# A scan round with all score products and sums on VectorE, TensorE's slot first in a five-part tile, and two changes of order

**Profiler page.** How to read it: one execution, slowest core, us unless ns; L and a number is a source line. 1 busy time by engine, 2 the same in 40 slices (tenths; PEclk the granted TensorE clock), 3 DMA queues, 4 the chain that set the end, 5 groups by cost and what they waited for, 6 DMA issues and landing times. The chain is left out here.

```text
span 3300.9 us, 58140 instructions
## 1 busy us (share of the span) xinstructions
PE 2815.0 (85%) x11920; PEld 2128.4 (64%) x11920; DVE 2972.7 (90%) x3609; ACT 2753.6 (83%) x15215; POOL 1960.3 (59%) x813
## 2 busy tenths in 40 slices
PE   6996888888888888888898988898988889888877
PEld 5884666666666666666665666666666666666656
DVE  4776999999999999999999999999999999999942
ACT  1223999999999999999898999999998989999961
POOL 0002666766666666666666666666666666666643
PEclk9998999999999999999898999999999989999989
DMA  5553334342434343333434343333333343333326
GB/s 157 156 156 78 106 91 123 91 132 82 125 92 116 104 109 105 104 107 87 124 86 125 90 115 108 100 113 98 107 97 112 93 119 95 109 109 99 106 80 236
DMA packets 129328, 366.56 MB, mean 111 GB/s; under 512 B 19760, under 2 KB 24128, under 8 KB 129088
## 3 DMA queue, kind: packets, MB, share of 16 engines
q1 hardware_dynamic: 123968, 347.17, 37.1%
q10 hardware_dynamic: 5120, 17.30, 1.3%
HBM read 216.02 MB, written 148.37 MB: 110 GB/s over the span
## 5 line engine op out<-in xcount | busy, mean ns | idle before, releaser
L692 POOL TENSOR_TENSOR r_rms<-ms,neg_half 128x16 f32<-128x16 f32 x192 | 680.6, 3545 | 590.9 <-ACT z_sq L886 583.7
L804 PE MATMUL ps<-exp_xt,up_t 128*128 128x512 f32 x1152 | 623.0, 683 | 235.7 <-DVE hidden L1050 194.0
L893 ACT ACTIVATE z<-z,r_rms 128x64 f32<-128x64 f32 x3072 | 753.0, 338 | 5.6 <-POOL r_rms L692 5.6
L886 ACT ACTIVATE z_sq<-z 128x65 bf16<-128x65 f32 x3072 | 740.6, 252 | 0.0
L782 PE MATMUL ps<-w_scan,both_t 128*128 128x256 f32 x3072 | 703.7, 383 | 0.7 <-ACT both_t L858 0.7
L1014 DVE TENSOR_TENSOR prod<-ps,s_exp 128x1536 f32<-128x1536 f32 x384 | 656.9, 1752 | 13.2 <-PE ps L782 7.2
L782 PEld LDWEIGHTS ps<-w_scan,both_t 128*128 128x128 f32 x3072 | 592.1, 193 | 84.7 <-ACT both_t L858 1.1
L886 ACT ACTIVATION_READ_ACCUMULATOR z_sq<-z 128x1 f32 x3072 | 599.7, 195 | 0.0
L804 PEld LDWEIGHTS ps<-exp_xt,up_t 128*128 128x128 f32 x1152 | 236.2, 216 | 537.6 <-DVE hidden L1050 258.6
L866 ACT ACTIVATE prod_act<-prod_act 128x64 f32<-128x64 f32 x2304 | 553.1, 248 | 10.7 <-DVE prod_act L947 10.7
L817 PE MATMUL ps<-down_t,hidden 128*128 128x256 f32 x2304 | 525.3, 380 | 0.0
(11 more groups left out here) (115 smaller groups left out, 3429.1 us busy)
## 6 DMA issues: line engine op xcount, KB each, us to landing
state<-X SPq DMA_DIRECT2D x404, 256.0 KB, 3.2
left<-state SPq DMA_DIRECT2D x384, 256.0 KB, 3.8
gate_all<-gate_dram SPq DMA_DIRECT2D x256, 256.0 KB, 4.2
xb<-in_L_attn_x_dram SPq DMA_DIRECT2D x16, 512.0 KB, 3.6
state<-ident_rows SPq DMA_DIRECT2D x16, 512.0 KB, 4.2
xnt_dram<-xn_t ACTq DMA_DIRECT2D x16, 512.0 KB, 3.6
exp_xt<-xnt_dram SPq DMA_DIRECT2D x16, 512.0 KB, 4.4
v_dram<-exp_x SPq DMA_DIRECT2D x16, 512.0 KB, 4.6
```

The lines of the kernel that those rows point to most:

```text
L692: pool.tensor_tensor(r_rms[u % 2][:, :], ms[u % 2][:, :], neg_half[:, :], ALU.pow).then_inc(rms_ready, 1)
L804: mm = pe.matmul(ps[H[e % 2]][:, :], up_t[:, e, k, :], exp_xt[:, k, :], start=(k == 0), stop=(k == KC - 1))
L886: ins = nc.scalar.activation(z_sq[:, j, :], z[u % 2][:, j, :], ACT.Square, scale=(1 + j % LANES) * HD ** -0.5, accum_out=ms[u % 2][:, j:j ...
L893: ins = nc.scalar.activation(z[u % 2][:, j, 0:HD], z[u % 2][:, j, 0:HD], ACT.Copy, scale=r_rms[u % 2][:, j:j + 1])
```

**Starting point.**

| | before |
|---|---|
| median of 3 runs | 3315.47 us (3305.52 to 3316.34) |
| profiled execution | 3302.74 us, span 3300.9 us |
| TensorE busy | 2815.0 us (85%) |
| VectorE busy | 2972.7 us (90%) |
| ScalarE busy | 2753.6 us (83%) |
| GpSimd busy | 1960.3 us (59%) |
| ScalarE, sums of score products | 553.1 us activations, 444.7 us accumulator reads |

**Reference program.**

```python
def _combine(left, right, W):
    q = left.reshape(B, T, LANES, hd)
    k = right.reshape(B, T, LANES, hd)
    v = ((left + right) @ W).reshape(B, T, LANES, hd)
    scores = jnp.einsum('btld,btmd->btlm', q, k) * hd ** (-0.5)
    att = jax.nn.softmax(scores, axis=-1)
    z = jnp.einsum('btlm,btmd->btld', att, v)
    denom = (1.0 + jnp.arange(LANES, dtype=z.dtype))[None, None, :, None]
    z = _rms_norm(z) / denom
    return left + z.reshape(B, T, C)

def _pscan2(x, W, identity):
    d = 1
    while d < T:
        ident = jnp.broadcast_to(identity.astype(x.dtype), (B, d, C))
        shifted = jnp.concatenate([ident, x[:, :-d]], axis=1)
        x = _combine(shifted, x, W)
        d *= 2
    return x
```

**Change tried.** The products and the sums of scores of all four tiles are one VectorE instruction each; ScalarE's sums, their tile and their semaphores are gone. The shared tile has five parts of 12 rows: the products take parts 1 to 4, the mix takes parts 0 to 3, and TensorE's tile is part 0. TensorE's turn of round u+4 comes ahead of the expert products; VectorE's sum of scores comes ahead of the sum of exponentials. The wait for TensorE's part of the round before stands ahead of both halves of the weighing.

```diff
@@ -49,7 +49,6 @@
 LEFTS = 6
 STORED_BACK = 8
 GATES = 8
-ACT_TILES = 1
 OUT_UNROLL = 4
 ROUTER_STEPS = 11
 
@@ -527,10 +526,9 @@
         left = [nb(f"left{j}", [P, G, C]) for j in range(LEFTS)]
 
         rel = nb("rel", [P, G, MD, HD])
-        prod_act = nb("prod_act", [P, ACT_TILES * LANES * MD, HD])
-
-        prod = nb("prod", [P, G * LANES * MD, HD])
-        mixed = prod[:, :, :].rearrange("p (t l m) d -> p t l (m d)", t=G, l=LANES)
+        shared_tile = nb("prod", [P, (G + 1) * LANES * MD, HD])
+        prod = shared_tile[:, LANES * MD:, :]
+        mixed = shared_tile[:, 0:G * LANES * MD, :].rearrange("p (t l m) d -> p t l (m d)", t=G, l=LANES)
         z = [nb(f"z{j}", [P, GL, HD + 1]) for j in range(2)]
         z_sq = scan.enter_context(nc.sbuf_tensor("z_sq", [P, GL, HD + 1], mybir.dt.bfloat16))
         score = [nb(f"score{j}", [P, GL, LANES]) for j in range(2)]
@@ -551,8 +549,8 @@
         left_free = sem("left_free")
         both_ready, both_turned, both_copied, v_ready, v_free = (sem(n) for n in (
             "both_ready", "both_turned", "both_copied", "v_ready", "v_free"))
-        prod_act_ready, prod_ready, score_act, score_raw, score_max, score_shifted, score_exp, exp_sum = (sem(n) for n in (
-            "prod_act_ready", "prod_ready", "score_act", "score_raw", "score_max", "score_shifted", "score_exp", "exp_sum"))
+        prod_ready, score_raw, score_max, score_shifted, score_exp, exp_sum = (sem(n) for n in (
+            "prod_ready", "score_raw", "score_max", "score_shifted", "score_exp", "exp_sum"))
         rel_ready, w_split, sum_inverted, share_ready, mixed_ready, eps_set = (sem(n) for n in (
             "rel_ready", "w_split", "sum_inverted", "share_ready", "mixed_ready", "eps_set"))
         pairs_ready, z_ready, z_pe_ready, z_pe_copied, sq_done, rms_ready, z_scaled = (sem(n) for n in (
@@ -564,10 +562,9 @@
             "up_ready", "hidden_ready", "gated_ready", "y_ready", "part_ready"))
         T_BANK, Z_BANK, V_BANKS, H, Y = 0, 1, (2, 3), (4, 5), (6, 7)
 
-        PE_TILE = G - 1
-        Z_DVE = PE_TILE * LANES
+        PE_TILE = 0
+        Z_DVE = (PE_TILE + 1) * LANES
         z_pe = ps[Z_BANK][:, 0:C].rearrange("p (l d) -> p l d", l=LANES)
-        DVE_ROWS = (G - ACT_TILES) * LANES
 
 
 
@@ -833,10 +830,10 @@
                         values(i, u + 2)
                     if u == 0:
                         token_values(i)
+                    if not last or u + 4 < UNROLL:
+                        turn(i, u + 4, 0)
                     for e in experts_of(u):
                         up(i, e)
-                    if not last or u + 4 < UNROLL:
-                        turn(i, u + 4, 0)
 
                 pe.sem_inc(both_turned, 2)
                 pe.wait_ge(w_split, 1)
@@ -858,15 +855,6 @@
                     nc.scalar.copy(both_t[u % 3][:, :, 2 * h * P:(2 * h + 2) * P],
                                    ps[T_BANK][:, :].rearrange("p (k t) -> p k t", k=KC)).then_inc(both_copied, 1)
 
-                def sum_scores(i, u):
-
-                    act.wait_ge(prod_act_ready, UNROLL * i + u + 1)
-                    for j in range(ACT_TILES * LANES * MD):
-                        o = prod_act[:, j, :]
-                        ins = nc.scalar.activation(o, o, ACT.Copy,
-                                                   accum_out=score[u % 2][:, DVE_ROWS + j // MD, 1 + j % MD:2 + j % MD])
-                    ins.then_inc(score_act, 1)
-
                 def exp(i, u):
                     act.wait_ge(score_shifted, UNROLL * i + u + 1)
                     nc.scalar.activation(s_exp[u % 2][:, :, :], s_exp[u % 2][:, :, :], ACT.Exp, scale=HD ** -0.5).then_inc(score_exp, 1)
@@ -878,10 +866,10 @@
                     wait_past(act, sq_done, n)
                     act.wait_ge(z_pe_ready, n + 1)
                     act.wait_ge(left_free, n + LEFTS - 1)
-                    nc.scalar.copy(z[u % 2][:, Z_DVE:GL, 0:HD], z_pe).then_inc(z_pe_copied, 1)
+                    nc.scalar.copy(z[u % 2][:, 0:Z_DVE, 0:HD], z_pe).then_inc(z_pe_copied, 1)
                     act.wait_ge(z_ready, n + 1)
-                    for j in range(GL):
-                        if j == Z_DVE:
+                    for j in (*range(Z_DVE, GL), *range(Z_DVE)):
+                        if j == 0:
                             act.wait_ge(z_pe_copied, n + 1)
                         ins = nc.scalar.activation(z_sq[:, j, :], z[u % 2][:, j, :], ACT.Square,
                                                    scale=(1 + j % LANES) * HD ** -0.5, accum_out=ms[u % 2][:, j:j + 1])
@@ -915,8 +903,6 @@
                         exp(i, u + 2)
                     if not last or u + 3 < UNROLL:
                         copy_turned(i, u + 3, 1)
-                    if not last or u + 3 < UNROLL:
-                        sum_scores(i, u + 3)
                     scale(i, u)
                     if u == 0:
                         copy_values(i)
@@ -932,7 +918,6 @@
                         square(0, 0)
                     copy_turned(0, u, 0)
                     copy_turned(0, u, 1)
-                    sum_scores(0, u)
                     if u < 2:
                         exp(0, u)
                 copy_turned(0, 3, 0)
@@ -940,40 +925,31 @@
 
             @block.vector
             def _(dve):
-                def products(o, first, count, u):
-
-                    q = left[u % LEFTS][:, first:first + count, :].rearrange("p t (l d) -> p t l d", l=LANES).unsqueeze(3)
-                    k = rel[:, first:first + count, :, :].unsqueeze(2)
-                    return nc.vector.tensor_tensor(o[:, 0:count * LANES * MD, :].rearrange("p (t l m) d -> p t l m d", t=count, l=LANES),
-                                                   q.broadcast_to([P, count, LANES, MD, HD]),
-                                                   k.broadcast_to([P, count, LANES, MD, HD]), ALU.mult)
-
-                def products_for_act(i, u):
+                def products(i, u, last=False):
+
                     n = UNROLL * i + u
                     dve.wait_ge(rel_ready, n + 1)
                     dve.wait_ge(left_loaded[u % LEFTS], 16 * BATCH * ((UNROLL // LEFTS) * i + u // LEFTS + 1))
-                    wait_past(dve, score_act, n)
-                    products(prod_act, G - ACT_TILES, ACT_TILES, u).then_inc(prod_act_ready, 1)
-
-                def products_for_dve(i, u, last=False):
-                    n = UNROLL * i + u
                     if u == 1 and isinstance(i, int) and not last:
                         dve.wait_ge(score_raw, n)
                     else:
                         wait_past(dve, z_ready, n - 1)
-                    products(prod, 0, G - ACT_TILES, u).then_inc(prod_ready, 1)
+                    q = left[u % LEFTS][:, :, :].rearrange("p t (l d) -> p t l d", l=LANES).unsqueeze(3)
+                    k = rel[:, :, :, :].unsqueeze(2)
+                    nc.vector.tensor_tensor(prod.rearrange("p (t l m) d -> p t l m d", t=G, l=LANES),
+                                            q.broadcast_to([P, G, LANES, MD, HD]),
+                                            k.broadcast_to([P, G, LANES, MD, HD]), ALU.mult).then_inc(prod_ready, 1)
 
                 def sum_scores(i, u):
                     n = UNROLL * i + u
                     dve.wait_ge(prod_ready, n + 1)
-                    nc.vector.tensor_reduce(score[u % 2][:, 0:DVE_ROWS, 1:LANES],
-                                            prod[:, 0:DVE_ROWS * MD, :].rearrange("p (a m) d -> p a m d", m=MD),
+                    nc.vector.tensor_reduce(score[u % 2][:, :, 1:LANES],
+                                            prod.rearrange("p (a m) d -> p a m d", m=MD),
                                             AX_X, ALU.add).then_inc(score_raw, 1)
 
                 def largest(i, u):
                     n = UNROLL * i + u
                     dve.wait_ge(score_raw, n + 1)
-                    dve.wait_ge(score_act, n + 1)
                     nc.vector.tensor_reduce(s_max[u % 2][:, :], score[u % 2][:, :, :], AX_X, ALU.max).then_inc(score_max, 1)
 
                 def shift(i, u):
@@ -1006,9 +982,8 @@
                         dve.wait_ge(score_raw, n + 2)
                     else:
                         dve.wait_ge(z_ready, n)
+                    wait_past(dve, z_pe_ready, n)
                     for h in range(2):
-                        if h == 1:
-                            wait_past(dve, z_pe_ready, n)
                         a = s_exp[u % 2][:, h * GL // 2:(h + 1) * GL // 2, 1:LANES].rearrange("p (t l) m -> p t l m", l=LANES).unsqueeze(4)
                         v = v_bank(h)[:, :, 1:LANES, :].unsqueeze(2)
                         ins = nc.vector.tensor_tensor(mixed[:, h * G // 2:(h + 1) * G // 2, :, :].rearrange("p t l (m d) -> p t l m d", m=MD),
@@ -1023,12 +998,12 @@
 
                     dve.wait_ge(mixed_ready, UNROLL * i + u + 1)
                     for h in range(2):
-                        t0, count = h * G // 2, min(G // 2, PE_TILE - h * G // 2)
```

(19 more changed lines are left out.)

**Forecast.** VectorE was taken to set the pace in the scan, busy 576 of 600 us. From 3315 us, 163 added, 88 (exponential wait) and 40 (GpSimd stalls) removed gave 3350 us, range 3300 to 3400 us.

**Outcome.** Run time went down by 1.6%.

The kernel after takes 3257.76 us (median of 4 runs, 3255.99 to 3258.54) against 3310.49 us of the kernel before on the same chip (3302.6 to 3316.34): ratio 0.9841, 95% interval 0.9816 to 0.9867. It is 1.6% faster. The profiled spans are 3254.2 and 3300.9 us.

What follows compares the result with a forecast made beforehand.

Steps and rivals of the forecast that it cites:

- the earlier turn: TensorE's turn ahead of the expert products: said to help TensorE, which VectorE hardly waits for; given no time.
- added work: On VectorE in the scan: longer sum of scores, one product instruction, direct step; +0.85 us a round, +163 us over 192 rounds.
- waiting for the exponential: VectorE's sum of exponentials waits 88 us in all for ScalarE's exponential; claimed to go nearly whole, -88 us.
- the stalls against GpSimd: VectorE's shares stand still until GpSimd's addition ends; of roughly 0.4 us a round 0.2 counted as gained, some 40 us.
- the sum of scores: On VectorE, grows from 2304 to 3072 elements at 1.06 ns an element: +0.81 us a round.
- The step from the products to their sum: On VectorE, the sum now follows its own products directly, losing an overlap of about 0.1 us a round.
- One product instruction instead of two: On VectorE, saves only the fixed part of an instruction, about 0.07 us once overlap is counted.
- the cover of the sum of scores: On VectorE, the sum of scores' 3.3 us gives ScalarE's exponential time to finish; part of the 88 us term.
- The forecast's own case for the other side: Nearly all VectorE stalls at shares and pairs and its idle time vanish: 3250 us at best, likelier 3295; faster 0.16.

**Why the prediction was wrong.**

The forecast was 3350 us, slower; the kernel measured 3257.76 us, faster. The main cause of the measured outcome is that the chain through ScalarE comes earlier, by the earlier turn on TensorE and by the loss of ScalarE's sums together. That gave VectorE back 158 us of standing still against GpSimd's additions and 86 us of waiting for the exponential, 244 us in all, against about 190 us of added work. The strongest single part is the earlier turn: put alone on the kernel before, it brought the time from 3310.06 to 3127.06 us, by 183 us and with no added work. Moving the products and sums to VectorE, with the slot and the tile that go with it, is the part that costs: with both changes of order but ScalarE's sums kept, the kernel took 3125.24 us, 132 us less than with the move. The gains overlap, so they do not add up: with only the turn put back behind the expert products, the kernel after took 3284.05 us, so that there the early turn is worth 26 us, and without it the kernel would still have been faster than before.

**The steps that failed: 40 us for the stalls against GpSimd, and nothing for the earlier turn.** The forecast was a sum: 163 us of added work, less 88 us of waiting for the exponential, less 40 us of stalls, and no term for the turn. Against the 88 us by which the change in time was missed (35 us slower was forecast, 53 us faster measured), the stalls are 118 us too small and the added work about 26 us too small.

**"The earlier turn helps TensorE, which VectorE hardly waits for."** The forecast gave it no time at all, since VectorE's direct wait for TensorE in the scan was 7 us. The wait went through two other engines. In one of the worst rounds of the kernel before, TensorE turned the next chunk only behind eight expert products, 6.5 us after its input was ready (2.60 us on average over all rounds); ScalarE, which works through its list in order, stood idle 3.54 us for the turned chunk, its exponential ended at 1522.06 us, and VectorE stood idle 3.19 us for it. With the turn alone moved, ScalarE's wait for the turn fell from 190.7 to 26.3 us, VectorE's wait for the exponential from 88.2 to 0.7 us, the shares from 110.5 to 49.7 us of busy time and the shift from 66.6 to 41.3.

**The added work: the sum of scores was sized right, the rest was not.** The sum of scores was forecast at +0.81 us a round and grew by 0.80 (2553 to 3353 ns between the two kernels that have both new orders and differ in the move alone), 154 us. The forecast's whole was +163 us; what came is about 190. A gap ahead of the products, which now follow the last instruction that writes z directly, costs 24 us and was not in the forecast. The step from the products to their sum, forecast at 0.1 us a round, costs 0.12, 23 us. One product instruction instead of two gave about 12 us back (3.45 to 3.39 us from its start to the next).

**The wait for the exponential: sized right.** It was forecast to go nearly whole and went (88.2 to 2.4 us). The forecast credited ScalarE's freed time and the cover of the sum of scores, and that reason holds: with the late turn and all sums on VectorE, 52.0 us of waiting stayed without the cover and 2.4 with it. It is one of two ways: with the turn alone, ScalarE keeping its 12 sums a round and the old order on VectorE, 0.7 us was left. So where the turn is early the cover is worth nothing, and the new order of the two sums costs 26 us (3231.94 us without it, 3257.76 with it), since the sum starts only after the products have ended; with the late turn it is worth 28 us (3311.75 to 3284.05), the 50 us of waiting that it covers less that step.

**The stalls against GpSimd were the term of the sum that was mis-sized most.** 40 us were counted, all at the shares. The shares gave 69.5 us, the pairs 65.9 and the shift 22.3, 158 us in all. The forecast's own case for the other side named stalls at shares and pairs, and thought 3250 us possible at best, which is near what came, but gave it little weight. Of the 158 us, the early turn is needed for 27.5 at the shares; the other 130 were gone too when the turn alone was put back. At the pairs the path is visible: GpSimd's addition that forms the new state waited for ScalarE's scaling 138.6 us before (115.5 with the turn alone) and 15.3 after the sums had left ScalarE, and the number of pairs that began beside that addition went from 119 of 192 (143 with the turn alone) to none. That VectorE stands still beside such additions, and what it costs, was tested by letting GpSimd's additions start about 2 us earlier, beside the shares: shares 41.0 to 284.9 us, kernel 3257.76 to 3497.8 us.

**Moving ScalarE's sums gave back no more than it cost.** With the late turn, the move left the time where it was (ratio 1.0025, interval 1.0 to 1.005): it gave back 164 us of stalls and waiting, 66 of them at the pairs, and added about as much work. With the early turn most of what it could give back was gone already, all but some 63 us at the pairs, and it cost 105 us in the old order of the sums and 132 us in the new. ScalarE was 98% busy in the kernel with the turn alone (590.8 of 600 us), and VectorE still was the one that set the pace (597.0).

What stays open: the slot and the tile were moved together with the sums in every run, so what they did by themselves is not shown; and the new order of the sums with ScalarE's sums kept and the late turn was not run.

**What to carry to other kernels.**

- The price of a late instruction is read from who waits for it and who waits for those in turn, not from the limiting engine's own list of waits. Here a turn of 0.6 us behind expert products cost 183 us of 3310, while VectorE waited 7 us for TensorE directly in the scan.
- An in-order engine should do what others wait for ahead of what itself has to wait: up to eight products, some with a late gate, stood in front of a turn whose input was ready.
- Before work is moved off an engine that looks full, look for what it waits for: ScalarE lost 190.7 us to the late turn, and ending that wait gave 183 us, while taking 12 sums a round off it gave none. And here a group whose mean was far above its median (shares 576 against 209 ns) stood still, and its time came back by timing, not by less work.

**What the runs showed of the hardware.**

GpSimd's power operation does not hold VectorE up as its additions do. In the kernel after:

```profile
1503.11 2.92 POOL L689 TENSOR_TENSOR r_rms<-ms,neg_half 128x16 f32<-128x16 f32 x1
...
1503.35 0.95 DVE L1011 TENSOR_TENSOR prod<-prod 128x768 f32<-128x768 f32 x1
```

The pairs, two SBUF inputs, take their plain 0.95 us wholly inside the 2.92 us of the power operation, while beside an addition of GpSimd (1529.42 to 1531.61 us in the kernel before) the same instruction, begun at 1530.80, took 1.61 us. So not every GpSimd instruction that reads SBUF blocks VectorE's two-input instructions for the whole of its span; here it was the wide additions. In the Trainium skill, "SBUF — State Buffer", section "Who interferes with whom", an engine that issues first has the shared pair "for the whole instruction". Read so, the power operation, which reads SBUF too, would have held the pairs until 1506.03 us; the measured 0.95 us decides against that here.

In the other direction the power operation was held up. In the kernel before, the 26 that did not start inside one of VectorE's wide two-input instructions took at most 2.91 us, and those that did took up to 5.23; its mean was 3545 ns before and 2976 ns after.
